# A 256x256 mixing matrix kept as two factors of rank 64, in the first layer of a fused two-layer kernel

**Profile.** The page is one execution under the profiler, slowest core; times in us unless marked ns, Lnnn a source line. Parts: engine busy times, 40 slices in busy tenths (PEclk is TensorE's granted clock), DMA queues, the critical chain, the costliest instruction groups (busy, mean ns, idle before and its releaser), DMA issues.

```text
span 1087.9 us, 19824 instructions
## 1 busy us (share of the span) xinstructions
PE 1042.4 (96%) x6630; PEld 619.5 (57%) x6630; DVE 763.2 (70%) x1811; ACT 581.1 (53%) x1124; POOL 421.9 (39%) x493
## 2 busy tenths in 40 slices
PE   7999999999999999999999999999999999999996
PEld 6765335564435333354333533456667986679996
DVE  4699999768788897788886699243485555555552
ACT  3563566646677887747666566641432244453320
POOL 2020232625643134521434512555637833344332
PEclk9999999999999999999999999999999999999999
DMA  6334113322324656723342511233434432222322
GB/s 192 124 94 122 51 49 106 93 76 77 100 75 140 187 175 193 216 78 99 105 126 85 140 55 37 65 75 74 103 83 98 99 62 38 45 36 40 50 43 27
DMA packets 85732, 101.50 MB, mean 93 GB/s; under 512 B 17632, under 2 KB 73312, under 8 KB 85632
## 3 DMA queue, kind: packets, MB, share of 16 engines
q1 hardware_dynamic: 70752, 80.60, 25.7%
q0 software_dynamic: 14880, 19.64, 9.5%
HBM read 55.76 MB, written 41.14 MB: 89 GB/s over the span
## 4 chain that ended last, share of the span: by engine, by line
PE 70%; DVE 19%; issue 4%; ACT 4%; POOL 1%; DMA 1%; SPq 0%; POOLq 0%; DVEq 0%; ACTq 0%
PE psum L2167 12%; PE psum L2189 9%; PE psum L2119 9%; PE psum L2152 8%; PE psum L2105 7%; DVE psum L1881 7%; PE psum L2085 4%; DVE mx L1883 3%; PE psum L2161 3%; PE psum L2071 3%; PE psum L2126 2%; PE psum L2088 2%; ACT probs_mem L1360 2%; PE psum L2092 2%; PE psum L2038 2%
## 5 line engine op out<-in xcount | busy, mean ns | idle before, releaser
L1360 ACT ACTIVATE probs_mem<-psum 128x512 f32<-128x512 f32 (+1 forms) x464 | 233.6, 585 | 103.3 <-PE psum L2105 98.6
L1881 DVE CUSTOM_DVE_ANT_1 psum<-psum,masking 128x640 f32<-128x640 f32 (+3 forms) x256 | 256.9, 1046 | 31.1 <-PE psum L2088 28.2
L2105 PE MATMUL psum<-stack_mem 98*128 98x512 bf16 (+3 forms) x768 | 170.9, 327 | 6.0 <-ACT probs_mem L1360 2.4
L1259 POOL DMA_INDIRECT out<-yout,labels x68 | 108.9, 1602 | 164.7 <-DVE yout L1961 78.1
L1200 POOL TENSOR_SCALAR_AFFINE_SELECT probs_mem<-probs_mem 128x512 f32<-128x512 f32 x104 | 67.7, 653 | 237.4 <-ACT probs_mem L1360 237.1
L2105 PEld LDWEIGHTS psum<-stack_mem 98*128 98x128 bf16 x768 | 65.0, 97 | 104.5 <-ACT probs_mem L1360 21.5
L1385 ACT ACTIVATE gated<-psum 128x512 f32<-128x512 f32 x68 | 40.6, 597 | 150.9 <-PE psum L2152 68.9
L2119 PE MATMUL psum<-probs_mem,v 128*17 128x512 f32 (+3 forms) x1152 | 116.0, 490 | 0.6 <-ACT heads_out L1367 0.2
L2189 PE MATMUL psum<-w_mem,gated 128*128 x480 | 114.4, 381 | 0.0
L1883 DVE TENSOR_REDUCE mx<-psum 128x4 f32<-128x512 f32 (+2 forms) x96 | 96.6, 1040 | 19.5 <-PE psum L2093 11.8
L2085 PE MATMUL psum<-stack_mem 96*128 96x512 bf16 x256 | 94.8, 383 | 8.6 <-DVE mx L1881 5.1
(11 more groups left out here) (243 smaller groups left out, 1770.1 us busy)
## 6 DMA issues: line engine op xcount, KB each, us to landing
block<-routed SPq DMA_DIRECT2D x68, 129.0 KB
w_mem<-in_w13T SPq DMA_DIRECT2D x16, 512.0 KB, 4.4
qk_parts<-w_mem SPq DMA_DIRECT2D x16, 384.0 KB, 2.6
stack_mem<-qk_parts SPq DMA_DIRECT2D x32, 192.0 KB, 3.0
w_mem<-in_x SPq DMA_DIRECT2D x8, 512.0 KB, 5.3
out<-w_mem SPq DMA_DIRECT2D x8, 512.0 KB, 4.1
x_late<-out SPq DMA_DIRECT2D x8, 512.0 KB, 5.0
stack_mem<-qk_parts SPq DMA_DIRECT2D x32, 128.0 KB, 2.6
```

Of the source, the lines that this page charges most:

```text
L1259: e.indirect_dma_start(out_rows, bass.IndirectOffsetOnAxis(ap=to, axis=0), youts[w % NYOUT], None, bounds_check=NBATCH * SEQ - 1, oob_is_e ...
L1360: e.activation(probs[probs_of(m)][:, hh:hh + n, q0:CH], grid(turn[step][0][:, 0:n * (CH - q0)], n), ACT.Exp, scale=float(HD) ** -0.5).then ...
L1881: e.tensor_tensor_reduce(keys, keys, masked(w), 1.0, -3e38, ALU.add, ALU.max, to).then_inc(sem["max"], 1)
L2105: m = e.matmul(bk[:, i * (CH - q0):(i + 1) * (CH - q0)], s[0:STACK + NMAX, kt // TPR, GRP, kt % TPR * P:(kt % TPR + 1) * P], s[0:STACK + N ...
```

**Old kernel.**

| | before |
|---|---|
| time, median of 3 runs | 1090.14 us (1088.01 to 1091.58) |
| span of the profiled execution | 1087.9 us |
| PE busy (TensorE matmul) | 1042.4 us, 96% |
| DVE busy (VectorE) | 763.2 us, 70% |
| ACT busy (ScalarE) | 581.1 us, 53% |
| the chain that ended last | PE 70%, DVE 19%, issue 4%, ACT 4% |
| x1 products, L2038, over the four batches | 30.4 us busy |
| square products, L2029, over the four batches | 15.5 us busy |
| filler matmuls "warm", L1997 | 26.5 us busy, 174 of them |

**Reference program.**

```python
# first layer, on xn = layernorm(x); W_theta, W_phi are 64x256, W_g is 256x256
theta_x = einsum('bnf,lf->bnl', xn, W_theta)
phi_x   = einsum('bnf,lf->bnl', xn, W_phi)
fun_g_x = einsum('bnf,of->bno', xn, W_g)
att = einsum('bnl,bml->bnm', theta_x, phi_x) / 16      # no softmax
x1  = x + einsum('bnm,bmo->bno', att, fun_g_x)
# second layer, on layernorm(x1): rmsnorm, q/k/v with rope, causal attention of
# 16 heads of 16 (4 k/v heads), output projection, rmsnorm, top-2 of 8 experts
# (gated FFN of width 512), added to x1
```

**Change tried.** The mix is no longer formed. With W_phi^T as loaded weight, the first square step is `inner = (G W_phi^T)/16` (256x64, the 64 columns loaded twice side by side), the second `outer = inner^T W_g^T` (64x256, present in partitions 0 to 63 and again in 64 to 127). A new stage theta forms `W_theta xn^T` (64 rows) for rows 0 to 511 in partitions 0 to 63, and for rows 512 to 1023 in partitions 64 to 127. An x1 step is two matmuls with 64 rows of weights, one on each half of the partitions, into two banks; its tiles are j and j+4 where they were 2i and 2i+1. The pair product is gone. The plan is made anew with these steps.

```diff
-    "weights": (("SP", 8.5),), "pair": (("PE", 1.9), ("ACT", 0.5)), "prepare": (("DVE", 2.0),),
+    "weights": (("SP", 8.5),), "prepare": (("DVE", 2.0),),
-    "xnT": (...), "square": (("PE", 1.8), ("ACT", 0.49)), "x1": (("PE", 1.77), ("DVE", 0.61)),
+    "xnT": (...), "square": (("PE", 0.9), ("ACT", 0.33)), "theta": (("PE", 1.95), ("ACT", 0.49)), "x1": (("PE", 0.55), ("DVE", 0.61)),
...
+def banks_of(step):
+    return max_banks(*step[3:]) if step[0] == "max" else KD if step[:2] == ("gram", 0) else 2 if step[0] == "x1" else 1
...
+        if stage == "theta":
+            return [("xnT", b, TPB // 2 - 1)] + [("x1", b - 1, HALF - 1)] * (b > 0)
         if stage == "x1":
-            return [("square", b, 1), ("xnT", b, TPB // 2 - 1)]
+            return [("square", b, 1), ("theta", b)]
         if stage == "stats2":
-            return [("x1", b, at[1] // 2)]
+            return [("x1", b, at[1] % HALF)]
...
-                elif stage == "pair":
-                    for k in range(KD):
-                        m = e.matmul(bk[:, k * D:(k + 1) * D], wp_f[:, k * P:(k + 1) * P], wt_f, start=True, stop=True)
...
                 elif stage == "square":
                     if second:
+                        for k in range(KD):
+                            m = e.matmul(bk[:, 0:D], inner[:, k], wgT_s[:, k], start=(k == 0), stop=(k == KD - 1))
                     else:
-                    for r in range(KD):
-                        for k in range(KD):
-                            m = e.matmul(bk[:, r * D:(r + 1) * D], lhs[:, k, r * P:(r + 1) * P], rhs[:, k], ...)
+                        for r in range(KD):
+                            for k in range(KD):
+                                m = e.matmul(bk[:, r * P:(r + 1) * P], gram[:, k, r * P:(r + 1) * P], phi_s[:, k], ...)
+                elif stage == "theta":
+                    for k in range(KD):
+                        for i in range(2):
+                            m = e.matmul(bk[i * LATENT:(i + 1) * LATENT], wtheta_s[:, k], xnT[b % 2][:, k, i * CH:(i + 1) * CH], ...)
                 elif stage == "x1":
-                    for c in range(2):
-                        j = 2 * i + c
-                        for k in range(KD):
-                            m = e.matmul(bk[:, c * D:(c + 1) * D], xnT[b % 2][:, k, j * P:(j + 1) * P], mix[:, k], ...)
+                    for i in range(2):
+                        rows_of = slice(i * LATENT, (i + 1) * LATENT)
+                        m = e.matmul(bk[:, i * CH:i * CH + D], theta_s[rows_of, j * P:(j + 1) * P], outer[rows_of], start=True, stop=True)
```

More of the change, by code:

```diff
@@ L174 @@
 WORK_OF = {
-    "weights": (("SP", 8.5),), "pair": (("PE", 1.9), ("ACT", 0.5)), "prepare": (("DVE", 2.0),),
+    "weights": (("SP", 8.5),), "prepare": (("DVE", 2.0),),
     "load_x": (("SP", 1.0),), "stats": (("DVE", 0.33),), "aggr": (("DVE", 0.07),), "norm1": (("DVE", 0.08),), "xn": (("ACT", 0.49),),
-    "xnT": (("PE", 0.44), ("ACT", 0.49)), "square": (("PE", 1.8), ("ACT", 0.49)), "x1": (("PE", 1.77), ("DVE", 0.61)),
+    "xnT": (("PE", 0.44), ("ACT", 0.49)), "square": (("PE", 0.9), ("ACT", 0.33)), "theta": (("PE", 1.95), ("ACT", 0.49)), "x1": (("PE", 0.55), ("DVE", 0.61)),
     "stats2": (("DVE", 0.34),), "aggr2": (("DVE", 0.07),), "norm2": (("DVE", 0.08),), "h": (("ACT", 0.49),), "hT": (("PE", 0.44), ("ACT", 0.49)),
@@ L241 @@
 RING = 7
-IN_RING = ("pair", "xnT", "gram", "square", "x1", "hT", "v", "k_mm", "q1_mm", "q2_mm", "max", "maxT", "score", "wo", "gate_wo", "rank",
+IN_RING = ("xnT", "theta", "gram", "square", "x1", "hT", "v", "k_mm", "q1_mm", "q2_mm", "max", "maxT", "score", "wo", "gate_wo", "rank",
            "blockT", "up", "gatedT", "down")
@@ L298, in needs @@
             return [("load_x", 0)]
-        if stage == "pair":
-            return [("load_x", 0)]
         if stage == "load_x":
@@ L315, in needs @@
         if stage == "xn":
-            return [("norm1", b, NORM1_STEPS * (at[1] // HALF + 1) - 1)] + in_order(step) + [("hT", b - 2, TPB // 2 - 1)] * (b > 1) + [("pair",)] * (b == 1)
+            return [("norm1", b, NORM1_STEPS * (at[1] // HALF + 1) - 1)] + in_order(step) + [("hT", b - 2, TPB // 2 - 1)] * (b > 1)
         if stage == "xnT":
-            return [("xn", b, 2 * at[1] + 1)]
+            return [("xn", b, 2 * at[1] + 1)] + [("q2_mm", b - 2, QR - 1), ("v", b - 2, 1)] * (b > 1)
         if stage == "gram":
@@ L321, in needs @@
         if stage == "square":
-            return [("square", b, 0), ("pair",)] if at[1] else [("gram", b, gram_steps(b) - 1)]
+            return [("square", b, 0) if at[1] else ("gram", b, gram_steps(b) - 1)]
+        if stage == "theta":
+            return [("xnT", b, TPB // 2 - 1)] + [("x1", b - 1, HALF - 1)] * (b > 0)
         if stage == "x1":
-            return [("square", b, 1), ("xnT", b, TPB // 2 - 1)]
+            return [("square", b, 1), ("theta", b)]
         if stage == "stats2":
-            return [("x1", b, at[1] // 2)]
+            return [("x1", b, at[1] % HALF)]
         if stage == "aggr2":
@@ L474, in project @@
         steps += [(2, ("gram", b, i)) for i in range(gram_steps(b))] + [(2, ("square", b, i)) for i in range(2)]
-        steps += [(3, ("xnT", b, c)) for c in range(TPB // 2)] + [(4, ("prepare",))] * (b == 0)
+        steps += [(3, ("xnT", b, c)) for c in range(TPB // 2)] + [(3, ("theta", b))] + [(4, ("prepare",))] * (b == 0)
         for i in range(TPB // 2):
@@ L536, in plan @@
     END = NBATCH * WHOLE
-    streams = [(iter([(-1000.0, ("weights",))]), False), (iter([(-1000.0, ("pair",))]), False), (iter([(0.0, ("gate_wo",))]), False), (scores(), False), (((pv_at[s] + 1, s) for s in pvs), False), (masks(), False), (maxima(), False),
+    streams = [(iter([(-1000.0, ("weights",))]), False), (iter([(0.0, ("gate_wo",))]), False), (scores(), False), (((pv_at[s] + 1, s) for s in pvs), False), (masks(), False), (maxima(), False),
                (stacks(), False), (((pv_at["pv", *chunk_at(m), last_kt[m % QR]] + 2, ("pack", *chunk_at(m))) for m in range(NBATCH * NKV * QR)), False),
@@ L567, in plan @@
         streams.append((spread_over(at, at + 8, [("base", b, j) for j in range(TPB)]), False))
-    per_batch = {"load_x": 1, "x1_store": 1, "x1_load": 1, "stats": TPB, "aggr": TPB, "norm1": 2 * NORM1_STEPS, "xn": TPB, "xnT": TPB // 2, "gram": 0, "square": 2, "x1": TPB // 2,
+    per_batch = {"load_x": 1, "x1_store": 1, "x1_load": 1, "stats": TPB, "aggr": TPB, "norm1": 2 * NORM1_STEPS, "xn": TPB, "xnT": TPB // 2, "theta": 1, "gram": 0, "square": 2, "x1": TPB // 2,
                  "stats2": TPB, "aggr2": TPB, "norm2": 2 * NORM2_STEPS, "h": TPB, "hT": TPB // 2, "v": 2, "k_mm": QR, "q1_mm": QR, "q2_mm": QR,
@@ L575, in seat @@
     def seat(step):
-        n = max_banks(*step[3:]) if step[0] == "max" else KD if step[:2] == ("gram", 0) else 1
+        n = banks_of(step)
         at = min(range(RING - n + 1), key=lambda i: max(empty[i:i + n]))
@@ L751, in mega_kernel @@
         w2_mem = sb("w2_mem", [P, NE * KF * D])
-        (*sets, gram_f, gw_f, mix_f, cosT, sinT, rot1, rot2, qk32_0, qres_0, split_f, cosK) = carve(
-            w13_mem, [TPB * D, TPB * D, KD * SEQ, KD * SEQ, KD * D, KD * D, KD * D, SEQ, SEQ, CH, CH, CH, CH, 2 * 3 * CH // 2, SEQ])
+        (*sets, gram_f, inner_f, outer_f, theta_s, cosT, sinT, rot1, rot2, qk32_0, qres_0, split_f, cosK) = carve(
+            w13_mem, [TPB * D, TPB * D, KD * SEQ, KD * SEQ, KD * D, KD * P, D, CH, SEQ, SEQ, CH, CH, CH, CH, 2 * 3 * CH // 2, SEQ])
         xn, xnT = [grid(v, TPB) for v in sets[0:2]], [grid(v, KD) for v in sets[2:4]]
         h, hT = xn, xnT
-        gram, gw, mix = grid(gram_f, KD), grid(gw_f, KD), grid(mix_f, KD)
+        gram, inner, outer = grid(gram_f, KD), grid(inner_f, KD), outer_f
         splits = [s.rearrange("p (s q) -> p s q", s=3) for s in (
             split_f.bitcast(BF16)[:, 0:3 * CH], split_f.bitcast(BF16)[:, 3 * CH:6 * CH])]
-        (wgT_f, pair_f, wqkv_f, x_even, x_odd, rot3, rot4, qk32_1, qres_1) = carve(
-            w2_mem, [KD * D, KD * D, KD * (QKV + NE), TPB * D, TPB * D, CH, CH, CH, CH])
+        (wgT_f, phi_f, wtheta_f, wqkv_f, x_even, x_odd, rot3, rot4, qk32_1, qres_1) = carve(
+            w2_mem, [KD * D, KD * P, KD * LATENT, KD * (QKV + NE), TPB * D, TPB * D, CH, CH, CH, CH])
         qk32, qres = (qk32_0, qk32_1), (qres_0, qres_1)
@@ L764, in mega_kernel @@
         cosK, sinK = cosK[0:2 * HK], cosK[2 * HK:4 * HK]
-        wgT_s, pairT, wqkv_s = grid(wgT_f, KD), grid(pair_f, KD), grid(wqkv_f, KD)
+        wgT_s, phi_s, wtheta_s, wqkv_s = (grid(v, KD) for v in (wgT_f, phi_f, wtheta_f, wqkv_f))
         x1 = [grid(x_even, TPB), grid(x_odd, TPB)]
@@ L833, in mega_kernel @@
         left_of = sb("left_of", [P, LAST * 3 * NE]).rearrange("p (g a e) -> p g a e", g=LAST, a=3)
-        wt_f, wp_f = sets[1][0:LATENT, 0:D], sets[1][0:LATENT, D:2 * D]
         blocks = [sb(f"block{i}", [P, RW]) for i in range(NBLK)]
@@ L886, in mega_kernel @@
         emptied = {
```

(73 more changed lines are left out.)

**Forecast.** TensorE was taken as fullest where the change acts (86.2 of 90 us busy), VectorE close behind; 10.5 us from batches 1 to 3 plus 2.5 at the start made 13 us, hence 1077 us, between 1069 and 1087.

**After the run.** The edit hardly moved the run time (-0.39%).

| | before | after |
|---|---|---|
| median of 12 runs each, side by side | 1089.2 us | 1085.23 us (1082.36 to 1087.87) |
| ratio after to before | | 0.9961, 95% interval 0.9949 to 0.9972 |
| span of the profiled execution | 1087.9 us | 1082.8 us |
| PE busy | 1042.4 us | 1030.4 us |
| products of the changed stages, busy | 48.0 us | 26.6 us |

The kernel is faster by 4 us, where 13 were forecast. TensorE got what it was promised: the sum of 48.0 us is L2038 30.4, L2029 15.5 and the pair product L2001 2.1; after, L2049 (x1) 10.2, L2041 (theta) 7.7, L2033 4.4 and L2027 4.3 (the squares) make 26.6, so 21.4 us fewer. These are their groups, PE by line and form: busy us, mean ns of one | idle before, in us, and what ended it.

A forecast was written before the change was run, and what follows sets the result against it.

The forecast's parts named there:

- The work taken from TensorE: Batches 1 to 3: cheaper squares and x1, less theta, save 5.3 us a batch, 16 us; without row-half overlap 10.5.
- The start-up: Batch 0, a chain with no other work: VectorE instead of x1 sets the pace, squares shrink; 2.5 us saved.
- Two thirds of 16 arrive: Batches 1 to 3: with VectorE busy 86.9 of 100 us after 300 us and filler in TensorE's gaps, 10.5 us count.
- The way to no gain: x1's two PSUM banks and bursts of adds delay maxima and scores; 5 us of waits, 1093 us; chance of slower 0.05.
- VectorE limits the later stretch: After 300 us VectorE is busy 86.9 of 100 us and filler stands in TensorE's gaps, so not all 16 us arrive.

**Why the prediction named the right side and three times the gain.**

**Main cause.** The change took 21.4 us of products from TensorE, and the time fell by only 4 us, because the remade order of steps laid the small norm operations of VectorE beside GpSimd's long ones. Five operations on 128x8 elements took 1.04 to 1.16 us instead of 0.17, each ending with one GpSimd operation of 1.15 to 1.27 us; TensorE stood 3.1 us for a maximum queued behind them and then ran 6.8 us at 1.2 GHz, where 16 records took 5.81 us instead of 3.62. A second such place, near 245 us, had waits of 1.5 and 1.3 us, and TensorE then ran 3.4 us at 1.2 GHz. With all GpSimd operations of that kind in batches 1 to 3 cut to 32 of 512 columns in both kernels, the old one took 1084.86 us and the new one 1073.05: 11.8 us apart, against 4 as they stand. So 7 to 8 us of the gain went to such waits and the clock behind them. The old kernel had such waits too, but gained only 5.0 us by the cut, and its clock had not fallen there. With only the six GpSimd operations of the first place cut, the new kernel took 1081.38 us for 1085.23.

That cut also shortens GpSimd's own chain, so it isn't the wait alone that is taken away; but TensorE's waits between 180 and 260 us were all on VectorE or ScalarE, 7.4 us of them, and fell to 0.3. The first place cost some 7 us, about half of it idle time (3.1 us and two waits of 0.3 and 0.2) and half the clock: in another profiled run, the same up to there, the lower clock lasted 3.4 us for 6.8, and TensorE was 1.7 us further on.

The Trainium skill's page "SBUF — State Buffer" (section "SBUF: two separate sides") states a rule for this: VectorE and GpSimd share one pair of ports, and whichever starts first, a GpSimd operation or a VectorE operation with two SBUF inputs or in a two-port mode, holds it for its whole instruction while the other waits. The trace agrees for the three slow ones at 183.5 to 186.8 us, which have two SBUF inputs and took 1.08 to 1.09 us, and for a maximum that reads PSUM, which took 1.21 us at 179.8 us beside that GpSimd stream, and 1.21 us where the stream was cut. Those at 181.2 and 182.4 us have one input; they fit only if they ran in a two-port mode, which no trace here shows.

**Point by point.**

- *The work taken from TensorE: 5.3 us a batch, 16 in batches 1 to 3, if row halves run side by side.* The mechanism held, the size was somewhat high. By start times, squares went from 3.56 to 1.93 us a batch, x1 from 7.18 to 2.40, and theta took 1.87: 4.5 us a batch, 13.6 for three. The two matmuls of an x1 pair start 0.01 us apart, so row halves do run side by side; but a step costs 0.63 us among other work, not 0.45. Theta was forecast at 1.9.
- *The start-up: 2.5 us, because x1 stops setting the pace, while the pair product saves nothing.* The number held (the first transposes of the next norm begin at 37.87 us for 40.72), the reason only in part, and its own terms (1.4 for x1, 2 for the squares, less 1.9 for theta) come to 1.5. The first x1 step bought 1.3 us, as its products took 0.66 us for 1.92 before the first addition; from there to those transposes both kernels take 10.1 us (30.61 to 40.72, 27.74 to 37.87), so the other three bought nothing. The larger part, 1.9 us, was had ahead of all this, where the forecast had nothing. The old order had the pair product and 30 fillers (5.7 us) ahead of G, which started at 15.4 us; without them G starts at 10.6 and ends 1.9 us sooner (20.6 for 22.5). It runs without a gap for 10.0 us and not 7.1, as TensorE wasn't at full clock yet: its records took 634 ns until 16 us and 379 from then on.
- *Two thirds of 16 arrive, since VectorE is nearly as full after 300 us and fillers stand in TensorE's gaps.* This is the step that failed: a share was taken from an average over 100 us of a later stretch. All of the removed work lies ahead of 240 us, and the loss was there too, where the new order put the norm chain and GpSimd side by side. When the probability product of 184 us came, 9.5 us of lead were there; 3.7 of them were gone 67 us later, where the kernel without the long GpSimd operations had 13.8 us over its own counterpart (238.2 against 252.0). Behind that no more was lost on balance: at one and the same expert product, near 880 us, the leads were 6.5 us and, with the GpSimd operations cut in both, 14.5.
- *The way to no gain: x1's two banks and bursts of additions delay the maxima.* Maxima were delayed, as that sentence has it, and by waits of its size; but the delay measured came through the norm chain and GpSimd, which it didn't have. That bursts or banks cost anything was not shown.
- *VectorE limits the later stretch.* It is full from 460 to 500 us, busy 39.6 of 40 us, and TensorE's own work is some 51 of the 70 us from 440 to 510; without the 50 fillers after 300 us the kernel was not faster but took 1088.88 us, as the clock fell to 0.84 from 440 to 510 us. But this took nothing from the gain, by the leads just given. Of the 16.4 us (13.6 and 2.8) that TensorE and the start-up gave, the two kernels with shortened GpSimd operations kept 14.5 in the experts and 14.6 at the end of the profiled runs, and 11.8 by the medians; where the rest goes is open.

Which changed duration put the norm chain under the splits, and whether another order of the same steps would give the 7 to 8 us back with all work done, was not tried.

**What to carry to other kernels.**

When one step of a finely interleaved kernel gets cheaper and the order is remade, size the gain in two parts: the work taken away, and what the new order lays side by side. Look for chains of tiny VectorE operations on SBUF beside long GpSimd operations on SBUF: each link may cost one GpSimd operation, not its own 0.17 us. A gap of a few microseconds in TensorE can then cost twice, as the clock falls behind it; and fillers that look like waste may be what holds that clock. Before a share is taken off for a stretch that is full, look whether the changed steps lie in it: here they all lay ahead of it.

**What the runs showed of the hardware that was not expected.**

- Beside a GpSimd stream without gaps, five small VectorE operations took 1.04 to 1.16 us, each ending with one of the GpSimd operations (1.15 to 1.27 us). With those at 0.23 to 0.26 us (32 columns) they took 0.13 to 0.17 us.
- The clock fell at 248.5 us without a long gap: the waits before it were of 1.50, 0.31 and 1.30 us, and TensorE was busy 6.9 of the 10 us from 240 to 250.
- At the same place of the same program the lower clock lasted 6.8 us in one execution and 3.4 in another. At the start, full clock came at 16.4 us in one and at 13.7 in another with the same first steps, which moved all that followed by 1.3 us.
- Two float32 matmuls on 64 rows each, into two banks, run side by side: 16 records of 256 columns in 2.29 us, where 32 on all 128 rows took 7.14 us.
